# Four banks for the tail groups' outputs, a group one chunk sooner, x two sets ahead, and the logits' transposes moved beside the next W_agg product

**Trace summary.** How to read it: one execution, slowest core, us unless ns; L and a number is a source line. 1 busy time by engine, 2 the same in 40 slices (tenths; PEclk the granted TensorE clock), 3 DMA queues, 4 the chain that set the end, 5 groups by cost and what they waited for, 6 DMA issues and landing times.

```text
span 973.8 us, 14361 instructions
## 1 busy us (share of the span) xinstructions
PE 957.1 (98%) x4548; PEld 745.2 (77%) x4548; DVE 760.6 (78%) x1332; ACT 674.1 (69%) x847; POOL 375.1 (39%) x301
## 2 busy tenths in 40 slices
PE   9999999999999999999999999999999999998996
PEld 3457787878787878878787878787878788777995
DVE  5679797888888887879797979799988888465443
ACT  1267878787878787877778787878788777543442
POOL 7953033324243323223232323232323431556555
PEclk9999999999999999999999999999999999999999
DMA  9999989899999999999999999999999899335510
GB/s 356 403 358 368 348 325 367 312 367 343 384 348 396 341 374 327 355 338 359 344 343 345 341 358 349 351 335 346 341 376 345 311 308 339 110 109 162 150 57 25
DMA packets 96153, 304.69 MB, mean 313 GB/s; under 512 B 12368, under 2 KB 22480, under 8 KB 96080
## 3 DMA queue, kind: packets, MB, share of 16 engines
q1 hardware_dynamic: 89712, 287.54, 81.3%
q0 software_dynamic: 6224, 15.94, 4.4%
q10 hardware_dynamic: 144, 0.30, 0.1%
HBM read 289.67 MB, written 14.52 MB: 312 GB/s over the span
## 4 chain that ended last, share of the span: by engine, by line
PE 89%; POOL 5%; DVE 2%; issue 1%; DMA 1%; ACT 0%; DVEq 0%; POOLq 0%; SPq 0%; ACTq 0%
PE agg L837 47%; PE agg L842 23%; PE hb L877 9%; PE yb L957 5%; PE hb L913 2%; POOL rs L437 2%; POOL tmp L446 2%; PE tb L890 1%; PE tb L867 1%; POOL h_f L446 1%; PE lb L922 1%; DMA xb<-in_x 1%; POOL out_x L497 1%; POOL rs L434 0%; DVEq L815 0%
## 5 line engine op out<-in xcount | busy, mean ns | idle before, releaser
L607 DVE TENSOR_TENSOR a_lo<-raw,a_hi 128x1024 fp32r<-128x1024 f32 x480 | 571.9, 1221 | 92.0 <-ACT a_hi L510 90.3
L510 ACT ACTIVATE a_hi<-raw 128x1024 fp32r<-128x1024 f32 x480 | 505.2, 1061 | 150.5 <-PE agg L842 79.6
L837 PE MATMUL agg<-a_hi,xw_hi 128*128 128x512 f32 x960 | 387.8, 404 | 0.2 <-ACT a_hi L510 0.2
L837 PE MATMUL agg<-a_hi,xw_lo 128*128 128x512 f32 x960 | 380.6, 396 | 0.0
L842 PE MATMUL agg<-a_lo,xw_hi 128*128 128x512 f32 x960 | 302.5, 396 | 0.0
L837 PEld LDWEIGHTS agg<-a_hi,xw_hi 128*128 128x128 f32 x960 | 181.1, 189 | 52.1 <-issue 9.4
L842 PEld LDWEIGHTS agg<-a_lo,xw_hi 128*128 128x128 f32 x960 | 180.8, 189 | 44.6 <-DVE a_lo L607 0.9
L837 PEld LDWEIGHTS agg<-a_hi,xw_lo 128*128 128x128 f32 x960 | 181.0, 189 | 39.9
L490 POOL DMA_INDIRECT records<-rec,pos_b x64 | 99.8, 1559 | 251.8 <-DVE pos_b L796 237.2
L472 POOL TENSOR_TENSOR veps<-mv,eps 128x4 f32<-128x4 f32 x16 | 16.4, 1025 | 282.8 <-DVE mv L752 282.8
L477 POOL TENSOR_SCALAR rec<-rec,mv,rstd 128x128 f32<-128x128 f32 x32 | 86.1, 2692 | 1.7
(11 more groups left out here) (141 smaller groups left out, 735.3 us busy)
## 6 DMA issues: line engine op xcount, KB each, us to landing
raw<-in_adj SPq DMA_DIRECT2D x512, 512.0 KB, 5.6
raw<-records SPq DMA_DIRECT2D x43, 132.0 KB, 2.1
xb<-in_x SPq DMA_DIRECT2D x22, 256.0 KB, 6.3
recs<-records SPq DMA_DIRECT2D x28, 132.0 KB, 3.0
recs<-in_x SPq DMA_DIRECT2D x10, 256.0 KB, 7.6
wd<-in_Wd POOLq DMA_DIRECT2D x4, 512.0 KB, 8.5
records<-zrec SPq DMA_DIRECT2D x8, 132.0 KB
records<-rec,pos_b POOLq DMA_INDIRECT x64
```

Of the source, the lines that this page charges most:

```text
L510: nc.scalar.activation(a_hi[:, t % RING], raw[:, t % RAW], ACT.Copy).then_inc(adj_hi, 1)
L607: nc.vector.tensor_tensor(a_lo[:, t % RING], raw[:, t % RAW], a_hi[:, t % RING].bitcast(F32), ALU.subtract).then_inc(adj_lo, 1)
L837: nc.tensor.matmul(agg[B % 2][:], wt[:, j, :], a_hi[:, t % RING, q, :], start=(j == 0 and wt is xw_hi), stop=False)
```

**Old kernel.**

| | before |
|---|---|
| time, median of 3 runs | 977.12 us |
| profiled execution, time / span | 975.6 / 973.8 us |
| TensorE busy | 957.1 us (98%) |
| VectorE, ScalarE, GpSimd busy | 760.6, 674.1, 375.1 us |
| chain that ended last, TensorE's share | 89% |
| TensorE busy in 826 to 890 us of the span (830:860, 860:890) | 27.81 and 26.81 of 30 us each |
| TensorE busy in 890:950 us | 60.00 of 60 us |
| VectorE `xb` bias add (L819) waits for `yb` in the tail | 24.1 us in 24 waits |
| granted TensorE clock | full in all slices |

**Task.**

```
def gnn(X, A_hat, w, W_agg):                  # X = layernorm(x)
    agg = relu((A_hat @ X) @ W_agg)
    s = sigmoid(w)[:, None]
    return s * agg + (1.0 - s) * X

def ffn(x, W1, b1, Wg, bg, Wd, bd):           # x = layernorm(x)
    H = gelu(x @ W1 + b1)
    probs = softmax(H @ Wg + bg)
    assign = argmax(probs)
    out = 0
    for e in range(8):
        y = H @ Wd[e] + bd[e]
        out = out + where(assign == e, probs[:, e] * y, 0)
    return out

x = x + gnn(layernorm(x), adj, ...)
x = x + ffn(layernorm(x), ...)
```

**Change tried.** The outputs of the tail's groups use four PSUM banks, the two `yb` and the two accumulators, and the wait of TensorE is for the tile four before instead of two. The third group starts at tick 507 instead of 508. In the first block's stretch, x set n + 2 is the latest requested at unit n, where it was n + 3. The transposes of block b's logits stand after the W_agg product of block b+1 instead of two ticks earlier (the last block's stay at their place), and ScalarE's copy of the accumulator waits for the gate's product and no longer for these transposes.

```diff
-AHEAD = RAW // CPU
...
-START = [453, 485, 508, 516, 531, 539, 547, 555, 563,
+START = [453, 485, 507, 516, 531, 539, 547, 555, 563,
...
+def logits_at(t):
+
+    b = block_at(t, CHUNKS + PE_Z)
+    if b is not None and b < BLOCKS - 1:
+        return b
+    b = block_at(t, PE_LG)
     return b if b == BLOCKS - 1 else None
...
+        def y_bank(g, k):
+
+            return (yb + agg)[k][:, 0:C] if g >= TAIL_G else yb[k % 2][:, 0:C]
...
-                while ahead < min(UNITS, 2 * n + 1 if n < AHEAD else n + AHEAD + 1):
+                while ahead < min(UNITS, 2 * n + 1 if n < 2 else n + 3):
...
                     act.wait_ge(adj_mm, (b + 1) * CHUNKS)
                     if b >= 1:
                         act.wait_ge(tb_mm, TB_N[(0, b - 1)] + 1)
-                        act.wait_ge(logit_mm, b)
+                        act.wait_ge(hid_mm, HID_N[(0, b - 1, HC)] + 1)
                     nc.scalar.copy(agg_t, agg[b % 2][:]).then_inc(agg_out, 1)
...
-                            nc.vector.tensor_tensor(sums, yb[k % 2][:, 0:C], bdb[:, bass.ds(e, C)], ALU.add
+                            nc.vector.tensor_tensor(sums, y_bank(g, k), bdb[:, bass.ds(e, C)], ALU.add
                                                     ).then_inc(ex_bd, 1)
...
-                b = block_at(t, PE_LG)
+                b = logits_at(t)
                 if b is not None:
                     pe.wait_ge(hid_act, HID_N[(0, b, HC)] + 1)
...
-                            if n >= 2:
-                                pe.wait_ge(ex_bd, n - 1)
+                            if g < TAIL_G or g == TAIL_G and k < 2:
+                                if n >= 2:
+                                    pe.wait_ge(ex_bd, n - 1)
+                            else:
+                                pe.wait_ge(ex_bd, n - GT + 1)
                             e = pe.value_load(ecol[0:1, n:n + 1], min_val=0, max_val=(E - 1) * C)
                             for h in range(HC):
-                                mm = nc.tensor.matmul(yb[k % 2][:, 0:C], eh[:, g % 2, h, k * P:(k + 1) * P],
+                                mm = nc.tensor.matmul(y_bank(g, k), eh[:, g % 2, h, k * P:(k + 1) * P],
                                                       wd[:, h, bass.ds(e, C)], start=(h == 0), stop=(h == HC - 1))
                             mm.then_inc(ex_y, 1)
```

More of the change, by code:

```diff
@@ L121, in late_at @@
     b = block_at(t, off)
+    return b if b == BLOCKS - 1 else None
+def logits_at(t):
[3 more added lines that the diff above has]
+    b = block_at(t, PE_LG)
     return b if b == BLOCKS - 1 else None
```

**Predicted.** The prediction took TensorE to bound the kernel nearly everywhere, busy 98% of the span. Its terms summed as 977.1 - 0.7 - 2.5 + 0.4 = 974.3 us, 8 times in 10 between 972.2 and 976.0 us.

**After the run.** About level: a run takes 0.29% less time than it did.

The changed kernel takes 973.75 us (median of 22 runs, 972.18 to 977.42) beside 976.62 us for the kernel before (22 runs, 975.62 to 978.53). The ratio is 0.9971, 95% interval 0.9965 to 0.9978: 0.29% faster, which is 974.3 us on the scale of the 977.12 us measured first.

What follows compares the result with a forecast made beforehand.

Steps and rivals of the forecast that it cites:

- the term for the banks: Tail: with four output banks, TensorE's 3.2 us of waits for VectorE's sums can go; 2.5 us counted as gain.
- the cost counted for the transposes: Blocks: logits' transposes beside the W_agg product instead of among the chunks' products; up to 1.2 us dearer, 0.4 us counted.
- this brake: Tail: layer products between output tiles also need VectorE's low part of the turned activations, so 0.7 us of waits stay.
- as long as the second part's records land in time: From about 890 us TensorE has hardly a gap, so earlier gains are kept on this condition; no size given.
- The last block's hole: Last block's W_agg product: its 0.75 us wait is lifted and a third-group layer product fills the hole; 0.7 us gain.
- the prediction's case for a slower kernel: f32 products in a row cost 0.15 us more in each of 15 blocks, tail gains nothing: 979.4 us; slower 0.04.
- The order of the x loads: First 62 us: x loads one set later change nothing, as none of TensorE's waits there ends on a DMA.

**Why the prediction was right in its sum, and wrong in its terms.**

The main cause of the gain is that TensorE's tail after the last adjacency product became 2.93 us shorter (109.27 to 106.34 us from that product to the last group's transposes), by three parts that act in three different places: 1.2 us from the four banks, 0.9 us from starting the third group one chunk sooner, 0.6 us from moving the logits' transposes (each measured alone over this stretch). The 0.2 us left over are no more than the difference between two traces whose kernels are alike in this stretch. The measured ratio of 0.9971 is 974.3 us on the scale of before, the very number forecast. That it came out so exactly is luck: the term for the banks was twice too large, the gain from the earlier start was missed where it arose, and the cost counted for the transposes did not show.

**The banks, forecast 2.5 us of the 3.2 us of waits.** This step failed; the banks give 1.2 us. First, the wait of 0.80 us near 859 us was counted as theirs and is not: it stands before a tile that waits for the third group's last tile, and that group keeps two banks in the changed code. With the banks alone the wait stood unchanged. The diff said so (`g < TAIL_G or g == TAIL_G and k < 2`). Second, the other two waits (1.27 and 1.16 us) did go, but TensorE then ran into two waits for VectorE's low copy (1.24 and 0.76 us in the changed kernel). VectorE is the late engine in this stretch, where it also builds the tile table of the second part (which expert and which rows each tile of the groups from 9 on has, numbered from 0), and more banks only let TensorE reach the next thing it needs from VectorE. The prediction named this brake and gave it 0.7 us, less than it took. Third, the clause "as long as the second part's records land in time" failed by a little. TensorE's weight loads in the kernel after:

```profile
891.83 0.45 PEld L879 LDWEIGHTS tb<-packed,recs 128*128 128x128 f32 x4 [0.17 <-DMA recs<-records]
892.69 0.97 PEld L972 LDWEIGHTS yb<-wd,eh 128*128 128x128 f32 x8 [0.41 <-issue]
893.86 0.97 PEld L972 LDWEIGHTS yb<-wd,eh 128*128 128x128 f32 x8 [0.20 <-issue]
```

The first group of the second part waits 0.17 us for its records, and the output tiles behind it start late. From that group's transposes to the next group's it is 7.50 us (891.93 to 899.43), before 7.04 us (894.96 to 902.00). With the banks alone the same weight load waited 0.27 us and the way took 7.64 us. With all of the change but the x order the profile shows no wait for the records, and yet the way took 7.46 us, so how much of the loss is the records' is not shown. The gain of 1.95 us between groups 7 and 8 (10.32 to 8.37 us between their transposes) shrinks to 1.3 us by group 10. The Trainium skill, page Perfetto Trace Analysis, section Matmuls, advises that independent matmul groups rotate through different PSUM banks, so that the evacuation of one overlaps the next. The trace agrees where that is what binds, with the 1.95 us between groups 7 and 8; what stays of it here is set by the next wait on the same engine.

**The last block's hole, forecast 0.7 us, from the lifted wait and the product that fills it.** Half right. Taking the transposes out of the way is worth 0.5 us in this stage: the W_agg product starts 1.54 instead of 2.04 us after the last product of a high part. Filling the remaining hole with a layer product is worth nothing there: with the start alone it took 15.32 us from that last product to the transposes of group 4, before 15.36 us, and a wait of 1.21 us for ScalarE's emptying of `tb` stood 3 us later (0.76 us in the whole change). A filled hole in front of a chain of other engines delays nothing and gains nothing, if the chain is what the next work waits for.

**What was missed: the earlier start takes a VectorE step out of a queue.** The wait of 0.80 us, counted for the banks, was VectorE's: it had a block's five softmax steps to do (the prediction named ranks and the tile table) before the third group's last bias add. Moving the third group by one tick puts this add ahead of the softmax steps in VectorE's program, and the wait is gone (with the start alone too). This is worth 1.06 us between groups 4 and 5, more than the 0.80 us in the bracket. TensorE's rows of the two output tiles, before and then after:

```profile
857.02 1.14 PE L957 MATMUL yb<-wd,eh 128*128 x8
858.97 1.15 PE L957 MATMUL yb<-wd,eh 128*128 x8 [0.80 <-DVE xb L819]
859.88 0.47 PE L877 MATMUL hb<-xnt_hi,w_hi 128*128 128x512 f32 x1
```

```profile
856.83 2.03 PE L972 MATMUL yb<-wd,eh 128*128 x16
858.61 0.47 PE L889 MATMUL hb<-xnt_hi,w_hi 128*128 128x512 f32 x1
```

From the first tile's start to the next layer product it is 2.86 us before and 1.78 us after, 1.08 us less. The bracket shows less than that because it counts from the first tile's modelled end, 1.14 us after its start, and two tiles in a row take only 1.78 us from start to start. The Trainium skill states on the page Perfetto Trace Analysis, section Identifying the Most-Contended Engine, that matmul busy time is no good measure of how close TensorE is to its limit, since pipelined instructions look smaller in the trace. The trace agrees that busy time misleads: it fell by 1.7 us though it did the same work.

**The transposes beside f32 work, forecast 0.4 us dearer.** Not borne out. The middle of the kernel took 0.18 us more over 13 blocks, which is inside the spread of the kernels that did not move the transposes (668.57 to 669.31 us). In a block the transposes and the W_agg product together take 0.07 us more (1.24 for 1.17 us), and one slow first product less gives 0.08 us back. The 2.17 us for 16 instructions in a row, on which the prediction's case for a slower kernel rested, is a length with a modelled end; from start to start the same 16 took 1.92 us (895.40 to 897.32), and others 1.70 us (853.24 to 854.94).

**The order of the x loads, forecast to give nothing.** Right as far as the times show: alone it was 1.0000 (0.9988 to 1.0012), and the change without it 0.9967 (0.9954 to 0.9980).

What stays open: the timed ratio without the banks, 0.9969 (0.9957 to 0.9981), lies lower than its stretch of 107.54 us would have it, 1.73 us shorter than before or 0.9982 by that alone. The share of the banks is therefore known from the traces, where it is the same with and without the other parts, and not from the times: with the banks alone the ratio was 0.9993 (0.9979 to 1.0006), which holds both 1.2 us and nothing.

**What to carry to other kernels.**

A wait that a change is meant to remove has to be matched with the condition in the code that it waits on, tile by tile; of three waits that looked alike here, one belonged to a group that the change left out. When an engine waits for a slower one at several places, removing one place is worth the distance to the next, so count the gain up to the next thing needed from the same engine. In programs whose steps are placed by hand, moving a step by one tick also changes which work of other engines stands ahead of it, and that can be worth more than the hole it was to fill.

**What was not expected of the hardware.**

VectorE stands idle before some of the bias adds in the tail though what they read is ready. Two rows of VectorE's timeline in the kernel after:

```profile
879.08 0.44 DVE L718 TENSOR_REDUCE et<-cmp 1x36 f32<-1x288 f32 x1
880.30 0.29 DVE L831 TENSOR_TENSOR xb<-yb,bdb 128x128 f32<-128x128 f32 x1 [0.78 <-DVE et L718]
```

The tile that is read here was done two microseconds earlier (the pair of tiles at 876.14, ending at 878.09), and yet 0.78 us pass after VectorE's last step; between the two the program only loads the expert's column into a register and passes semaphore waits. The same 0.77 us stand before four more adds between 874 and 886 us, which also follow steps of the tile table. Other adds of this stretch wait 0.39 to 0.57 us, and two that come right behind VectorE's long low copy (at 872.16 and 889.36 us) do not wait at all. The five are 3.9 us of VectorE in the stretch where TensorE waits for it; that the register load is the cause is only argued here and was not tried.
